# Two attention layers on one core: turning each head's row maxima into a row by VectorE and four transfers, or by two matmuls

## The chip, the cores and the metric

The kernel runs on one core of one Trainium2 chip, as one launch. The metric is device microseconds of that core for the whole launch. Engines are named as in the profile: PE (TensorE matmuls), PEld (its weight loads), DVE (VectorE), ACT (ScalarE), POOL (GpSimd) and SP (SyncE, which here only issues transfers). "ACTq" and "SPq" are the instruction queues of ACT and SP, where transfers are issued. The granted clock is the share of TensorE's 2.4 GHz that it was given.

## The reference, cut to what matters

Two layers, each `x = x + attention(group_norm(x))`, on x of (4, 32, 32, 768): four images of 1024 tokens, 12 heads of 64 channels, with relative position terms added to the scores.

```python
qkv = gn(x) @ Wqkv + b                    # q, k, v per head: 1024 x 64
bias = rel_h[..., :, None] + rel_w[..., None, :]
scores = scale * q @ k.T + bias           # 1024 x 1024 per head
attn = softmax(scores, axis=-1)
x = x + (attn @ v) @ Wproj + bproj
```

## The kernel before, in words

The program is a loop over 8 blocks (2 layers of 4 images, `lb`). A block has three stages: the projections to q, k and v and the position tables; the attention of 12 heads, taken as 6 pairs; and the output projection.

**The pair stage.** A head is cut into 8 steps (`STEPS`), each with 128 of the keys and all 1024 queries. Keys stand on the partitions of a score tile and queries along its free axis, so the maximum of a query's scores can't be had by a reduction of that tile. It is made ahead: for each head the scores are computed a second time, coarsely, with queries on partitions (`max_tile`, L546; 8 tiles per head), DVE reduces each tile to 128 negated maxima (`max_take`, L922), and the 8 columns form `nmax`, 128 partitions by 8. These numbers must then stand as one row of 1024 in partition 7 (`MAX_ROW`) of the four ring tiles that are the moving operand of the score matmuls, so that the product subtracts the maximum by itself.

**The row before the change.** `max_all` (DVE, L927) copies `nmax` four times into `nmax_all` (128 by 32). `max_row` (PE, L551) multiplies it by an identity (`idt`) into partitions 0 to 31 of PSUM bank 4; the fp32 product appears as two matmuls in the trace. `row` (DVE, L933) waits for that, and copies the result (32 by 128) to `rowf` in SBUF. `load_row` is in ACT's program: it waits for `row_ready` and issues one transfer of 16 KB (L787) that writes 32 stretches of 512 B into partition 7 of the four ring tiles of the next head. `scores` (L570, L572) of that head's first step waits for it (`row_loaded`).

**Order of the work.** Everything is written out by hand. In step t of a pair (16 steps: 8 of the even head e = 0, 8 of the odd head e = 1; u = t mod 8), PE works through a string of `ORDER[u]`: S S are the two parts of the scores of step t + 2 (`AHEAD` = 2), M is one max tile of a later head, A, B and C are the products of the probabilities of step t with the values (L585, L586 and, for the low parts, L591). R is `max_row`. The plain order is `SSMABC`, 12 matmuls of 512 columns. R stands in the step u = 3 (`LATE`), and since it writes bank 4, which a max tile also uses, M is moved to the end of that step, waits there for `row_ready`, and comes after B in the next step:

```python
ORDER = ["SSMABC"] * LATE + ["SSARBCM", "SSABMC"] + ["SSMABC"] * 3
```

The max tiles have one PSUM buffer in this stage, so each M waits for DVE's reduction of the one before (`max_taken`). ACT makes two exponentials of each score tile (L779 to `p32`, L782 to the high part of the probabilities), then, at u = 3, issues the row's transfer. DVE, in a step, does: at u = 3 `row`; then `max_take`; at u = 2 `max_all`; `low` (L939, the low part of the probabilities of step t + 2, which needs both exponentials); at t = 3 `recips` (L954, 1/sum of the pair before) and at t = 12 `normalise_pair` (L946). In the last pair of a block there are no more max tiles after the third step of its even head, and DVE and ACT take on statistics and roundings for the next stages instead.

**SP's queue** is one ordered list per pair: among others, the third transfer of bias rows of the even head, the operands of the next odd head's max tiles, then the store of the reciprocals (it waits for `recips`, L352), their two loads (L361), then the whole ring set of the next even head (`load_set`: L311, L314, L306), then the next bias rows of the odd head (L306, from `r_scratch`), which the scores at t = 10 wait for.

**Ahead of the first pair** of a block, the first head's max tiles stand between the value projections; `max_row` of it follows after 12 more matmuls of the last projection, ACT issues the row's transfer before it rounds that projection, and SP issues the first ring set at about the same time.

Of the kernel before, what the change touches and what calls it, by code (L numbers as in the profile page):

```python
# [5 lines left out]
F32 = mybir.dt.float32  # L6
F32R = mybir.dt.float32r
# [4 lines left out]
P = 128  # L12
LAYERS, B, HW, C = 2, 4, 32, 768
S = HW * HW
# [10 lines left out]
STEPS = 8  # L25
# [13 lines left out]
MAX_ROW = 7  # L39
MAX_REL = [slice(1, P, 4), slice(3, P, 4)]  # L40
SET = 4
# [14 lines left out]


LATE = 3
ORDER = ["SSMABC"] * LATE + ["SSARBCM", "SSABMC"] + ["SSMABC"] * 3


def two_layers(nc, x, wqkv, wproj, qk_bias, v_bias, proj_bias, by_row, by_col, code_max, code_score, ident, member, member_t,
               result):
    with ExitStack() as ctx:
        def sb(name, shape, dt=F32):
            return ctx.enter_context(nc.sbuf_tensor(name, shape, dt))

        def sem(name):
            return ctx.enter_context(nc.semaphore(name))
# [14 lines left out]
        R = sb("R", [P, 27 * S], F32R)  # L84
# [51 lines left out]
        bias_rows = attn  # L136
        first_x = attn
        wraw = sb("wraw", [P, 2, CT, WC])
        idt = sb("idt", [P, P])
        rowf = sb("rowf", [SET * STEPS, P], F32R)  # L140
        qkb = sb("qkb", [P, 2 * CT])
        vb = sb("vb", [P, CT])
        projb = sb("projb", [P, CT])
        memb = sb("memb", [P, CT, GROUPS])
        membt = sb("membt", [GROUPS, CT, P])
# [9 lines left out]
        nmax_all = sb("nmax_all", [P, SET, STEPS])  # L155
        rs = sb("rs", [P, 2 * S // P])

        ps = ctx.enter_context(nc.psum_tensor("ps", [P, 8, HALF], F32))
# [6 lines left out]
        consts = sem("consts")  # L165
# [27 lines left out]
        stage_stored = [sem("stage_stored0"), sem("stage_stored1")]  # L193
# [14 lines left out]
        row_loaded = [sem("row_loaded0"), sem("row_loaded1")]  # L208
        max_done = sem("max_done")
        max_taken = sem("max_taken")  # L210
        max_spread = sem("max_spread")
        row_done = sem("row_done")
        row_ready = sem("row_ready")
        sc_done = sem("sc_done")
        probs_ready = sem("probs_ready")
# [42 lines left out]
        def _(sp):  # L258
# [151 lines left out]
                    load_chunk(lb, lb // B, QKV_CHUNKS + 2)  # L410

            load_chunk(0, 0, 0)
            for dst, src in ((memb, member), (membt, member_t), (idt, ident)):
                sp.dma_start(dst[tuple([slice(None)] * len(dst.shape))], src).then_inc(consts, 16)
            load_chunk(0, 0, 1)
            sp.wait_ge(xs_ready, CT)
# [93 lines left out]
        def _(pe):  # L510
# [21 lines left out]
            def max_tile(e, g, n, j, first=False):  # L532
                if j == 0:
                    pe.wait_ge(max_ops[e], 64 * (g + 1))
                if first:
                    if j >= 2:
                        pe.wait_ge(max_taken, STEPS * n + j - 1)
                else:
                    pe.wait_ge(max_taken, STEPS * n + j)
                    if j == 0:  # L540

                        pe.wait_ge(row_ready, n)
                dst = D(1) if first and j % 2 else D(2)
                for half in range(2):
                    ks = slice(half * HALF, (half + 1) * HALF)
                    last = pe.matmul(dst[:, ks], Qm[e][:, j * P:(j + 1) * P], Km[e][:, ks], start=True, stop=True)  # L546
                last.then_inc(max_done, 1)

            def max_row(n):
                pe.wait_ge(max_spread, n + 1)  # L550
                pe.matmul(ps[0:SET * STEPS, 4, 0:P], nmax_all[:, :, :].rearrange("p v t -> p (v t)"), idt[:, :],  # L551
                          start=True, stop=True).then_inc(row_done, 1)

            def scores(e, g, n, u, s, part, guarded=True):
                if part == 0:
                    if u == 0:
                        pe.wait_ge(score_ops[e], 48 * (g + 1))
                        pe.wait_ge(row_loaded[e], 16 * (g + 1 + e))
                    if u in (0, 2):
                        pe.wait_ge(set_loaded[e][u // 2], (48 - 8 * u) * (g + 1))  # L560
                    if u in (4, 6):
                        pe.wait_ge(bias_loaded[e][u // 2 - 2], 16 * (g + 1))
                    if guarded:
                        pe.wait_ge(probs_ready, 2 * s - 2)
                ks = slice(u * P, (u + 1) * P)
                for half in range(2):
                    qs = slice(half * HALF, (half + 1) * HALF)
                    out = D(u % 2)[:, qs]
                    if part == 0:
                        pe.matmul(out, K1[e][:, ks], ring[:, SET * e + u % 4, qs], start=True, stop=False)  # L570
                    else:
                        last = pe.matmul(out, K2[e][:, ks], Q2[e][:, qs], start=False, stop=True)  # L572
                if part == 1:
                    last.then_inc(sc_done, 1)
# [19 lines left out]
            def pair(lb, p, last_pair):  # L594
                g = PAIRS * lb + p
                for t in range(2 * STEPS):
                    e, u = t // STEPS, t % STEPS
                    n, s = 2 * g + e, 2 * STEPS * g + t
                    f = (t + AHEAD) // STEPS
                    part = 0  # L600
                    for what in ORDER[u]:
                        if what in "ABC":
                            values(2 * p + e, n, u, s, "ABC".index(what))
                        elif what == "S":
                            if not (last_pair and f == 2):
                                scores(f % 2, g + f // 2, 2 * g + f, (t + AHEAD) % STEPS, s + AHEAD, part)
                                part += 1
                        elif what == "R":
                            if not (last_pair and e == 1):
                                max_row(n + 1)  # L610
                        else:
                            h = e + (1 if u < LATE else 2)
                            if not (last_pair and h > 1):
                                max_tile(h % 2, g + h // 2, 2 * g + h, (u - LATE) % STEPS)
                    if last_pair and t >= 12:
                        (group_sums, group_spread)[t % 2](lb + 1, (t - 12) // 2)
# [17 lines left out]
                    last = pe.matmul(ps[:, 5, CT * value + c:CT * value + c + 1], membt[:, c, :], gstat[:, 2 * value:2 * value + 1], start=True, stop=True)  # L634
                last.then_inc(norm_pe, 1)

            pe.wait_ge(consts, 48)
            for value in range(2):
                group_sums(0, value)
                group_spread(0, value)  # L640
            with pe.Fori(0, LAYERS * B) as lb:
# [58 lines left out]
                for j in range(CT, QKV_CHUNKS):  # L700
                    pe.wait_ge(ws_ready, CHUNKS * lb + j + 3)
                    for half in range(2):
                        d = 2 * (j - CT) + half
                        if d < 4:
                            pe.wait_ge(lo_staged, NSTAGED * lb + STAGED.index(("k", (2, 3, 5, 4)[d])) + 1)
                        else:
                            pe.wait_ge(v_evac, CT * lb + (1 if d == 4 else 4))
                        for k in range(CT):
                            last = token_group(j % 2, half, k, D(V_PLACE[d]))
                            if d == CT - 1:  # L710
                                last.then_inc(v_dead, 1)
                            elif k == CT - 1:
                                last.then_inc(v_done, 1)
                            if (d, k) in FIRST_MAX:
                                if (d, k) == (3, 4):
                                    pe.wait_ge(max_codes[0], 16 * (lb + 1))
                                    pe.wait_ge(v_evac, CT * lb + 3)
                                max_tile(0, PAIRS * lb, n0, FIRST_MAX[d, k], first=True)
                            if (d, k) == (5, 1):
                                max_row(n0)  # L720

                pe.wait_ge(v_evac, CT * lb + 5)
                pe.wait_ge(score_codes[0], 16 * (lb + 1))
# [44 lines left out]
        def _(act):  # L768
# [15 lines left out]
            def load_row(e, n):  # L784

                act.wait_ge(row_ready, n + 1)
                act.dma_start(R[MAX_ROW:MAX_ROW + 1, SET * e * S:SET * (e + 1) * S].bitcast(F32),  # L787
                              rowf[:, :].bitcast(F32)).then_inc(row_loaded[e], 16)

            def out_half(e, p, g, half):  # L790
                cols = slice(half * HALF, (half + 1) * HALF)
# [122 lines left out]
        def _(dve):  # L914
            for ring_sem, free in ((ws_ready, 2), (lo_ready, 2), (pv_done, PROBS), (out_taken, 2), (y_dead, 1), (y_evac, CT),
                                   (stored, 16), (sum_stored[0], 16), (sum_stored[1], 16), (out_moved, 16), (an_ready, 1),
                                   (stage_stored[0], 16), (stage_stored[1], 16), (row_loaded[1], 16)):
                dve.sem_inc(ring_sem, free)

            def max_take(e, n, j, first=False):  # L920
# [6 lines left out]
                dve.tensor_copy(nmax_all[:, :, :], nmax[:, e:e + 1, :].to_broadcast([P, SET, STEPS])).then_inc(max_spread, 1)  # L927

            def row(e, g, n):
                dve.wait_ge(row_done, n + 1)  # L930

                dve.wait_ge(row_loaded[1 - e], 16 * (g + 1))
                dve.tensor_copy(rowf[:, :], ps[0:SET * STEPS, 4, 0:P]).then_inc(row_ready, 1)  # L933

            def low(u, s):
                dve.wait_ge(probs_ready, 2 * (s + 1))
# [130 lines left out]
                dve.tensor_tensor(dst, D(V_PLACE[d]).rearrange("p (t h c) -> p t h c", t=4, h=4), high,  # L1067
                                  ALU.subtract).then_inc(v_evac, 1)

            dve.wait_ge(consts, 48)  # L1070
            for c in range(CT):
                dve.wait_ge(first_loaded[c], 16)
                x_stats(0, c, first_x)
# [155 lines left out]
```

## Time and profile before

| | |
|---|---|
| median of 3 runs | 4333.98 us (4333.78 to 4340.96) |
| the profiled execution's own time | 4339.94 us |
| its span in the profile | 4338.2 us |
| PE busy | 4117.8 us (95%), 19504 matmuls |
| DVE busy | 2737.6 us (63%) |
| ACT busy | 2088.2 us (48%) |
| mean granted clock | 0.971 |
| transfers | 845.86 MB, mean 195 GB/s |

Busy time of PE is modelled for pipelined matmuls; the distance from the start of one matmul to the next tells more. The row's part of the kernel is small in every sum, and what a step of the pair stage costs is read from its timeline. A row of the timeline has start, length, engine, line, operation, tiles, count, and in brackets how long the engine had been idle and what ended that.

### The profile page before, as it was taken

What the parts mean: (1) busy time and instruction counts of PE and PEld (TensorE: products, weight loads), DVE (VectorE), ACT (ScalarE), POOL (GpSimd) and SP (SyncE); (2) the same over time, 40 slices, a digit from 0 to 9 for tenths busy, and PEclk for the clock granted to TensorE, in tenths of its full rate; (3) what the DMA queues carried; (4) which work ended last, traced back from release to release, by engine and by line L of the source; (5) the groups of instructions that cost most, each with busy time, mean ns of one, the idle gap of its engine ahead of it and who ended that gap; (6) DMA issues with size and microseconds to landing.
All of it is one profiled execution on the core that took longest, in us unless ns stands there. A gap on an engine that the chain in (4) does not pass through costs nothing.

```text
span 4338.2 us, 59725 instructions
## 1 busy us (share of the span) xinstructions
PE 4117.8 (95%) x19504; PEld 3106.7 (72%) x19504; DVE 2737.6 (63%) x2717; ACT 2088.2 (48%) x2248; POOL 363.1 (8%) x119
## 2 busy tenths in 40 slices
PE   6989999899999999999999999999999999999998
PEld 5966689666886668866688666886668766687666
DVE  4368743787437874378643886538854488644885
ACT  2256622566226652266522665327643276423764
POOL 1100021000210002100111001100011000110001
PEclk9999999999999999999999999999999999999998
DMA  6466564665556655666456664566655566555664
GB/s 243 179 214 190 158 228 174 215 189 170 212 189 213 197 162 200 217 204 186 154 218 234 179 197 154 219 218 192 188 168 219 200 196 178 178 225 200 194 186 165
DMA packets 285124, 845.86 MB, mean 195 GB/s; under 512 B 50232, under 2 KB 128824, under 8 KB 263840
## 3 DMA queue, kind: packets, MB, share of 16 engines
q1 hardware_dynamic: 280240, 840.53, 59.2%
q8 instruction: 182, 2.98, 0.3%
q10 hardware_dynamic: 4608, 1.58, 0.1%
q14 instruction: 94, 0.77, 0.1%
HBM read 625.70 MB, written 235.14 MB: 198 GB/s over the span
## 4 chain that ended last, share of the span: by engine, by line
PE 70%; DMA 10%; DVE 7%; issue 6%; SPq 5%; ACT 1%; DVEq 0%; POOL 0%; ACTq 0%; POOLq 0%
PE ps L512 11%; PE ps L513 11%; PE ps L514 11%; DMA R<-r_scratch 7%; PE ps L546 6%; PE ps L585 5%; PE ps L586 5%; PE ps L591 5%; PE ps L570 5%; PE ps L572 5%; PE ps L667 4%; DVE R L939 3%; DMA recips_scratch<-rs 2%; SPq L314 2%; SPq L306 1%
## 5 line engine op out<-in xcount | busy, mean ns | idle before, releaser
L779 ACT ACTIVATE p<-ps 128x1024 f32<-128x1024 f32 x768 | 789.4, 1028 | 788.0 <-PE ps L572 787.2
L922 DVE TENSOR_REDUCE nmax<-ps 128x1 f32<-128x1024 f32 x768 | 937.7, 1221 | 325.7 <-PE ps L546 321.9
L939 DVE TENSOR_TENSOR R<-p,R 128x1024 fp32r<-128x1024 f32 x768 | 949.7, 1237 | 139.4 <-ACT R L782 132.0
L512 PE MATMUL ps<-R 128*128 128x512 f32 (+1 forms) x2880 | 1006.3, 349 | 21.9 <-DVE R L950 10.1
L513 PE MATMUL ps<-R 128*128 128x512 f32 (+1 forms) x2880 | 1001.6, 348 | 0.0
L514 PE MATMUL ps<-R 128*128 128x512 f32 (+1 forms) x2880 | 1001.1, 348 | 0.0
L782 ACT ACTIVATE R<-ps 128x1024 fp32r<-128x1024 f32 x768 | 785.9, 1023 | 0.0
L1147 POOL TENSOR_TENSOR R<-wraw,R 128x1536 fp32r<-128x1536 f32 x97 | 356.2, 3672 | 3739.7 <-ACT R L770 3737.8
L585 PE MATMUL ps<-R,V 128*65 128x512 f32 x1536 | 621.6, 405 | 1.9 <-ACT attn L770 1.9
L512 PEld LDWEIGHTS ps<-R 128*128 128x128 f32 x2880 | 547.0, 190 | 98.2 <-DVE R L950 12.3
L586 PE MATMUL ps<-R,V 128*64 128x512 f32 x1536 | 615.8, 401 | 0.0
L513 PEld LDWEIGHTS ps<-R 128*128 128x128 f32 x2880 | 547.3, 190 | 70.5
L514 PEld LDWEIGHTS ps<-R 128*128 128x128 f32 x2880 | 547.2, 190 | 68.5
L570 PE MATMUL ps<-R 128*128 128x512 f32 x1536 | 497.9, 406 | 76.5 <-DMA R<-r_scratch 73.1
L546 PE MATMUL ps<-R 128*128 128x512 f32 x1536 | 513.7, 417 | 54.3 <-DVE nmax L922 54.0
L572 PE MATMUL ps<-R 128*128 128x512 f32 x1536 | 490.0, 401 | 0.0
L591 PE MATMUL ps<-R,V 128*65 128x512 f32 x1536 | 487.7, 399 | 0.0
L570 PEld LDWEIGHTS ps<-R 128*128 128x128 f32 x1536 | 291.0, 193 | 196.0 <-issue 84.4
L546 PEld LDWEIGHTS ps<-R 128*128 128x128 f32 x1536 | 282.5, 195 | 177.4 <-DVE nmax L922 121.5
L572 PEld LDWEIGHTS ps<-R 128*128 128x128 f32 x1536 | 297.2, 193 | 68.6
L591 PEld LDWEIGHTS ps<-R,V 128*65 128x65 f32 x1536 | 211.8, 138 | 147.8 <-issue 9.0
L586 PEld LDWEIGHTS ps<-R,V 128*64 128x64 f32 x1536 | 211.2, 138 | 139.5 <-issue 9.5
(58 smaller groups left out, 2244.5 us busy)
## 6 DMA issues: line engine op xcount, KB each, us to landing
R<-q_scratch SPq DMA_DIRECT2D x96, 1024.0 KB, 6.8
R<-r_scratch SPq DMA_DIRECT2D x576, 128.0 KB, 5.8
wraw<-in_wqkv SPq DMA_DIRECT2D x74, 768.0 KB, 5.3
q_scratch<-R SPq DMA_DIRECT2D x48, 1024.0 KB, 4.6
k_scratch<-R SPq DMA_DIRECT2D x48, 1024.0 KB, 5.0
r_scratch<-R SPq DMA_DIRECT2D x48, 1024.0 KB, 5.5
R<-k_scratch SPq DMA_DIRECT2D x192, 256.0 KB, 4.3
R<-k_scratch SPq DMA_DIRECT2D x96, 512.0 KB, 6.0
```

The lines of the kernel that those rows point to most:

```text
L512: pe.matmul(out, a[0], b[0], start=first, stop=False)
L513: pe.matmul(out, a[0], b[1], start=False, stop=False)
L514: return pe.matmul(out, a[1], b[0], start=False, stop=last)
L546: last = pe.matmul(dst[:, ks], Qm[e][:, j * P:(j + 1) * P], Km[e][:, ks], start=True, stop=True)
L570: pe.matmul(out, K1[e][:, ks], ring[:, SET * e + u % 4, qs], start=True, stop=False)
L572: last = pe.matmul(out, K2[e][:, ks], Q2[e][:, qs], start=False, stop=True)
L585: pe.matmul(ps[0:HD + 1, 6 + part, :], vh[:, u, :], Ph[u % PROBS][:, qs], start=(u == 0), stop=False)
L586: pe.matmul(ps[0:HD, 6 + part, :], vl[:, u, :], Ph[u % PROBS][:, qs], start=False, stop=False)
L591: last = pe.matmul(ps[0:HD + 1, 6 + half, :], vh[:, u, :], Pl[u % PROBS][:, qs], start=False, stop=(u == STEPS - 1))
L779: act.activation(p32[:, u % 2, :], D(u % 2), ACT.Exp, scale=SCALE).then_inc(probs_ready, 1)
L922: dve.tensor_reduce(nmax[:, e, j:j + 1], D(1) if first and j % 2 else D(2), AX_X, ALU.max, negate=True).then_inc(max_taken, 1)
L939: dve.tensor_tensor(Pl[u % PROBS], p32[:, u % 2, :], Ph[u % PROBS], ALU.subtract).then_inc(lo_ready, 1)
```

## The change

PE's part of the row goes, with its identity, its transfer and its place in the order. DVE transposes `nmax_all` itself, in blocks of 32 by 32: after it partition 32b + i of `turned` holds column i of token block b. A second DVE instruction copies that to `rowf`, now 128 by 32. It is written by four transfers on ACT's queue, one for each 32 partitions, each with 32 stretches of 128 B; `row_loaded` counts 64 where it counted 16. Every step has the order `SSMABC`, and the first max tile of a head waits no more for `row_ready`.

```diff
-ORDER = ["SSMABC"] * LATE + ["SSARBCM", "SSABMC"] + ["SSMABC"] * 3
+ORDER = ["SSMABC"] * STEPS
...
-        idt = sb("idt", [P, P])
-        rowf = sb("rowf", [SET * STEPS, P], F32R)
+        turned = sb("turned", [P, SET * STEPS])
+        rowf = sb("rowf", [P, SET * STEPS], F32R)
...
-            for dst, src in ((memb, member), (membt, member_t), (idt, ident)):
+            for dst, src in ((memb, member), (membt, member_t)):
...
                     pe.wait_ge(max_taken, STEPS * n + j)
-                    if j == 0:
-
-                        pe.wait_ge(row_ready, n)
...
-            def max_row(n):
-                pe.wait_ge(max_spread, n + 1)
-                pe.matmul(ps[0:SET * STEPS, 4, 0:P], nmax_all[:, :, :].rearrange("p v t -> p (v t)"), idt[:, :],
-                          start=True, stop=True).then_inc(row_done, 1)
-
...
-                        pe.wait_ge(row_loaded[e], 16 * (g + 1 + e))
+                        pe.wait_ge(row_loaded[e], 64 * (g + 1 + e))
...
-                        elif what == "R":
-                            if not (last_pair and e == 1):
-                                max_row(n + 1)
...
-                            if (d, k) == (5, 1):
-                                max_row(n0)
...
-                act.dma_start(R[MAX_ROW:MAX_ROW + 1, SET * e * S:SET * (e + 1) * S].bitcast(F32),
-                              rowf[:, :].bitcast(F32)).then_inc(row_loaded[e], 16)
+                to = R[MAX_ROW:MAX_ROW + 1, SET * e * S:SET * (e + 1) * S].bitcast(F32).rearrange("o (t n) -> o t n", n=P)
+                for b in range(P // HW):
+                    rows = slice(b * HW, (b + 1) * HW)
+                    act.dma_start(to[:, :, rows], rowf[rows, :].bitcast(F32)).then_inc(row_loaded[e], 16)
...
             def row(e, g, n):
-                dve.wait_ge(row_done, n + 1)
-
-                dve.wait_ge(row_loaded[1 - e], 16 * (g + 1))
-                dve.tensor_copy(rowf[:, :], ps[0:SET * STEPS, 4, 0:P]).then_inc(row_ready, 1)
+                dve.wait_ge(max_spread, n + 1)
+
+                dve.transpose(turned[:, :], nmax_all[:, :, :].rearrange("p v t -> p (v t)")).then_inc(row_turned, 1)
+                dve.wait_ge(row_turned, n + 1)
+
+                dve.wait_ge(row_loaded[1 - e], 64 * (g + 1))
+                dve.tensor_copy(rowf[:, :], turned[:, :]).then_inc(row_ready, 1)
```

## Rows read from the trace of the kernel before

**Rows 1.** The page: its span, and the chain that ended last by engine.
```profile
span 4338.2 us, 59725 instructions
...
PE 70%; DMA 10%; DVE 7%; issue 6%; SPq 5%; ACT 1%; DVEq 0%; POOL 0%; ACTq 0%; POOLq 0%
```

**Rows 2.** Timeline, steps t = 2 to 6 of the second pair, without weight loads.
```profile
295.68 0.61 PE L570 MATMUL ps<-R 128*128 128x512 f32 x2
...
298.41 0.62 PE L570 MATMUL ps<-R 128*128 128x512 f32 x2
...
300.41 0.28 DVE L933 CAST rowf<-ps 32x128 fp32r<-32x128 f32 x1 [0.43 <-PE ps L551]
...
300.73 0.53 ACTq L787 DMA_DIRECT2D R<-rowf  x1
...
301.65 0.62 PE L570 MATMUL ps<-R 128*128 128x512 f32 x2
301.85 1.23 DVE L922 TENSOR_REDUCE nmax<-ps 128x1 f32<-128x1024 f32 x1 [1.15 <-PE ps L546]
...
302.76 1.03 ACT L779 ACTIVATE p<-ps 128x1024 f32<-128x1024 f32 x1 [1.30 <-PE ps L572]
...
304.12 0.24 DVE L954 RECIPROCAL rs<-rs 128x16 f32<-128x16 f32 x1
...
304.40 0.62 PE L570 MATMUL ps<-R 128*128 128x512 f32 x2
...
306.21 1.15 SPq L361 DMA_DIRECT2D recip<-recips_scratch  x2
...
307.45 0.62 PE L570 MATMUL ps<-R 128*128 128x512 f32 x2
```

**Rows 3.** Groups by line: the row's matmul and DVE's copy of 128 x 32.
```profile
L551 PE MATMUL ps<-idt,nmax_all 128*32 128x128 f32 x192 | 39.0, 285 | 0.0
...
L927 DVE COPY nmax_all<-nmax 128x32 f32<-128x32 f32 x96 | 17.4, 181 | 3.3
```

**Rows 4.** Chain in order of time: the wait for SP's bias rows in that pair.
```profile
312.80 7.72 DMA R<-r_scratch
```

**Rows 5.** Timeline of PE: waits of the scores for transfers, one of each place.
```profile
225.80 1.19 PE L570 MATMUL ps<-R 128*128 128x512 f32 x2 [2.90 <-DMA R<-r_scratch]
...
248.40 0.72 PE L570 MATMUL ps<-R 128*128 128x512 f32 x2 [1.82 <-DMA R<-r_scratch]
...
320.64 0.79 PE L570 MATMUL ps<-R 128*128 128x512 f32 x2 [2.02 <-DMA R<-r_scratch]
...
498.05 0.72 PE L570 MATMUL ps<-R 128*128 128x512 f32 x2 [0.23 <-DMA R<-rowf]
```

**Rows 6.** Waits over the whole span: us in total, times, longest.
```profile
PE ps L570 <- DMA R<-r_scratch: 73.1, 43, 3.0
...
PE ps L570 <- DMA R<-rowf: 2.5, 7, 0.9
```

**Rows 7.** Timeline of weight loads, t = 12 and 13: waits for DVE.
```profile
332.11 0.30 PEld L546 LDWEIGHTS ps<-R 128*128 128x128 f32 x2 [0.38 <-DVE nmax L922]
...
335.51 0.30 PEld L546 LDWEIGHTS ps<-R 128*128 128x128 f32 x2 [0.79 <-DVE nmax L922]
```

**Rows 8.** Timeline of SP, same pair: an issue that was held longer.
```profile
309.99 1.46 SPq L314 DMA_DIRECT2D R<-r_scratch  x1
```

**Rows 9.** Transfers by line over the span: KB each, median us to landing.
```profile
R<-rowf ACTq DMA_DIRECT2D x96, 16.0 KB, 2.3
...
recips_scratch<-rs SPq DMA_DIRECT2D x48, 8.0 KB, 1.5
```

**Rows 10.** Timeline of ACT's queue at the start of the first block's attention.
```profile
217.45 0.58 ACTq L787 DMA_DIRECT2D R<-rowf  x1
```

**Rows 11.** The tile rowf at 217 to 235 us: its one transfer's landing.
```profile
DMA to landing us min/median/max: 6.7/6.7/6.7
```

**Rows 12.** The tile rowf at 480 to 500 us, a block's last pair: likewise.
```profile
DMA to landing us min/median/max: 5.3/5.3/5.3
```

More of the change, by code:

```diff
@@ L58, with two_layers @@
 LATE = 3
-ORDER = ["SSMABC"] * LATE + ["SSARBCM", "SSABMC"] + ["SSMABC"] * 3
-def two_layers(nc, x, wqkv, wproj, qk_bias, v_bias, proj_bias, by_row, by_col, code_max, code_score, ident, member, member_t,
+ORDER = ["SSMABC"] * STEPS
+def two_layers(nc, x, wqkv, wproj, qk_bias, v_bias, proj_bias, by_row, by_col, code_max, code_score, member, member_t,
                result):
@@ L211, in two_layers @@
         max_spread = sem("max_spread")
-        row_done = sem("row_done")
+        row_turned = sem("row_turned")
         row_ready = sem("row_ready")
@@ L635, in group_spread @@
                 last.then_inc(norm_pe, 1)
-            pe.wait_ge(consts, 48)
+            pe.wait_ge(consts, 32)
             for value in range(2):
@@ L916, in _ @@
                                    (stored, 16), (sum_stored[0], 16), (sum_stored[1], 16), (out_moved, 16), (an_ready, 1),
-                                   (stage_stored[0], 16), (stage_stored[1], 16), (row_loaded[1], 16)):
+                                   (stage_stored[0], 16), (stage_stored[1], 16), (row_loaded[1], 64)):
                 dve.sem_inc(ring_sem, free)
@@ L1068, in value_low @@
                                   ALU.subtract).then_inc(v_evac, 1)
-            dve.wait_ge(consts, 48)
+            dve.wait_ge(consts, 32)
             for c in range(CT):
@@ L1216 @@
         "code_score": np.ascontiguousarray(code_score[1::2]),
-        "ident": np.eye(P, dtype=np.float32),
         "member": np.ascontiguousarray(member.reshape(CT, P, GROUPS).transpose(1, 0, 2)) / np.float32(C // GROUPS),
```

## The prediction, made before the changed kernel was run

> **What bounds the kernel now.** I read the page first, for the span and the chain that ended last [rows 1]: PE holds 70% of it, transfers and SP's queue 15% together, DVE 7%, ACT 1%. So PE's own instructions are worth their time, and beside them only waits in which PE is the one who waits. The timeline of a step comes next [rows 2], read from one L570 to the next: a plain step, 295.68 to 298.41, takes 2.73 us for 12 matmuls. The step with R, from 298.41 to 301.65, takes 3.24: 0.51 more. The one after is plain in length (2.75), and the one from 304.40 to 307.45 takes 3.05, since DVE is behind. Then I asked which waits PE has: for SP's bias rows and ring sets, 73.1 us in 43 waits, and 2.5 us in 7 for the row itself [rows 6]. The timeline shows their places [rows 5]: eight at the start of a block (2.90 in the first), seven at the third step of its first pair (1.82), and the other 28 at t = 10 of a middle pair (2.02 in the pair shown). Taking 2.9 and 1.7 for the first two kinds, the 28 have about 73 - 23 - 12 = 38 us, 1.35 each. Last, in the second half of a pair PE waits for DVE's reductions, 0.38 and 0.79 [rows 7].
>
> **PE's part, removed.** The two small matmuls show as 0.285 us each [rows 3], but what they cost is the lengthening of their step, 0.51 us. In the pair stage of a block they stand 11 times (5 pairs with two, the last with one). The twelfth, ahead of the first pair, is hidden: PE then waits 2.90 us for a ring set that SP sends, not for the row [rows 5]. If that cover were gone it would give back another 0.5 us per block.
>
> **M moved forward.** Now DVE stands idle in the step with R: 0.43 us until PE has made the row, then 1.15 until the late max tile is there [rows 2]. After the change the tile is ready before DVE asks: the four score matmuls and M take 6/12 of a step, so M is done at about 298.41 + 1.4 + 0.2 = 300.0. DVE is free for the row at 300.41 - 0.43 = 299.98.
>
> **DVE's part, added.** No transposition is in the trace. Its bounds are the copy of as many elements, 0.18 us [rows 3], and, if it passed over them twice, double the copy of the old row, 0.56 [rows 2]. I take 0.2, nearest the copy, since that has the same shape of 128 x 32; then 0.18 for the second copy, and some 0.05 for the wait between (L927 waited 3.3 us in 96 times, which is less): 0.45, against 0.28 now. The Trainium skill (page "VectorE: DVE Perf Modes", section "The three transpose paths") gives 311 ns for 128 x 128 bf16 on VectorE; no run here shows that, and by it the transposition of a quarter of the columns would lie within my bounds. So the row is ready at 300.45, and the first reduction of the next head starts then instead of at 301.85: 1.35 us earlier. Behind it in DVE's order stand the low part and at t = 3 the reciprocals, which move from 304.12 to about 302.8.
>
> **ACT's part, added.** One issue takes 0.53 us [rows 2]; SP's two equal issues L361 took 1.15 for both, so four take about 2.3 to 2.5 us. ACT's queue starts them near 300.5 while the engine still computes, and is free at about 302.9. The next exponentials would by then have been ready at 302.3 (they start at 302.76 now, 0.5 later for R). So they start 0.6 late, once per head, and ACT, which works about 2.0 of 2.75 us in a step, has made that up in the next. DVE's low part of that step waits with them. At t = 3 this meets slack; at t = 11 it is followed by the normalisation at t = 12, and PE's next M waits. I take 0.8 us there for the present 0.38 + 0.79. The ends: 0.2 if the exponentials don't come late at all, and 3 if the issues are held as in rival A.
>
> **SP's queue.** No instruction of it changes but the identity's transfer at the start, which I cost at nothing beside the loads around it. But its order hangs on the reciprocals: store, loads (306.21), ring set, then the bias rows from 312.80, which land 7.72 us later [rows 2, 4] and end PE's wait at 320.64 [rows 5]. With the reciprocals 1.3 us earlier, I let this chain land 1.2 us earlier. PE gets to t = 10 earlier by 0.51 + 0.3. In a pair with a wait of over 0.4 us the chain decides, so the first half of a middle pair gains 1.2; bounds 0 (the ring set is limited by what the DMA engines move) and 2.1 (the wait is gone, too).
>
> **The row's transfers.** 512 B stretches become 128 B ones, four issues in place of one. In a quiet queue one lands in 2.3 us; the reciprocals' store, of 128 stretches of 64 B, even in 1.5 [rows 9]. So the last of four lands at 300.5 + 1.9 + 2.3 = 304.7, and is needed at t = 6, at 306.7 or later: hidden by 2 us. Under load it isn't: 6.7 us at the start of a block [rows 11], 5.3 in its last pair [rows 12]. At the start one transfer is issued at 217.45 [rows 10]; the first of four would be issued near 217.0, so that the fourth lands near 217.0 + 1.9 + 6.7 = 225.6, where the scores start at 225.80 anyway, and a small excess goes into the next wait, 1.82 at 248.40 [rows 5]: nothing. In the last pair the scores now start at 498.05 after 0.23 of waiting for the row; with a fourth issue 1.9 later they start about 1.5 later. ACT has little to spare there, so I take +0.9 per block and no gain from R.
>
> **The sum**, per block: four middle pairs, each -1.2 in the first half and -0.51 - 0.1 (R, and M's waits 1.17 to about 0.8, less a quarter us that ACT's delay can cost elsewhere) in the second, -1.8: -7.2. The first pair: two R and 0.3 of waits: -1.3. The last: +0.9. Together -7.6, times 8: -61 us. The profiled execution took 4339.94 (span 4338.2), the median of the runs is 4333.98; a difference of 61 carries over: 4273, and I say 4275.
>
> **Rivals.**
> *A, slower: the issues are held on ACT.* The mechanism is ACT's queue at u = 3: one issue of SP took 1.46 us with its queue full [rows 8]. At that price four take 5.8 us, the exponentials at u = 4 start 4 us late instead of 0.6, the low part and the reduction behind it late too, and the M two steps on waits about 3 us. In 80 heads that is +250: about 4520. It decides from about 0.9 us per issue, where the wait has grown to the 0.75 us per head that the rest saves. Against it: 96 issues of L787 in the same surroundings, all near the 0.53 of [rows 2], and SP's long one had a full ring set ahead of it in its own queue. Chance 0.10.
> *B, the wait at t = 10 stays.* The ring set and rows are then limited by the moving of data and not by their issue, the middle pairs' first halves gain nothing: 32 x 1.2 = 38 less, about 4313. For it: 7.72 us for one set of bias rows [rows 4] says that much stands ahead. Against: those transfers also start earlier. Chance 0.12.
> *C, the small stretches land late.* Where the queue is loaded, the four transfers take turns with the large ones, and the row lands not 1.9 but some 5 us later in the last pair (one more loaded landing) and past the cover at the start: 8 x (4 + 1.5) = +44, about 4320, and up to 4345 if each of the four adds its own. The Trainium skill (page "DMA: Bandwidth & Descriptors", section "Specifications") has transfers below 512 B read and rewrite what they touch, which speaks against this change; the 1.5 us of the 64 B stretches [rows 9] shows no such loss in a quiet queue, the loaded case no row shows. Chance 0.08.
> *D, more.* The waits at t = 10 and for M nearly vanish: another 28 x 0.6 + 32 x 0.7 = 39: about 4235. Chance 0.12.
>
> **The numbers.** Forecast 0.58. About 0.2% (8.7 us) is what a measurement of this kernel can tell from no change. Faster: forecast 0.58, D 0.12, B 0.09, C 0.03: 0.82. Same: rest of B 0.03 and part of C 0.04: 0.07. Slower: A 0.10 and the far end of C 0.01: 0.11. The range, 4238 to 4332, takes in D nearly whole, B, and the near part of C, and leaves out A.
>
> **What would show it.** L551 gone; steps at u = 3 and 4 of 2.75 us; a transposition and a copy of about 0.2 us each; 384 issues of L787's line near 0.53; the wait of the scores for r_scratch down from 73 us to 45 or so; L954 about 1.3 us earlier after the step's start; the wait for rowf in the last pair up to about 2 us in each block. I would be wrong if the exponentials behind the four issues start over 1 us late, if the wait at t = 10 grows by what PE gains, or if the row lands past t = 6 in middle pairs.

## The result and the profile after

The changed kernel takes 4303.83 us (median of 6 runs, 4291.44 to 4313.91), the kernel before 4334.19 (6 runs, 4328.83 to 4347.49). The ratio is 0.9923, with a 95% interval of 0.9899 to 0.9946: faster by 0.8%, some 30 us. Forecast were 4275 in a range of 4238 to 4332: the right side and in the range, but half of the gain that was forecast is missing.

The page of the changed kernel, its span and chain, to be held against [rows 1]:

```profile
span 4302.4 us, 59548 instructions
...
PE 70%; DMA 8%; DVE 7%; issue 6%; ACT 4%; ACTq 2%; SPq 2%; DVEq 0%; POOL 0%; POOLq 0%
```

Transfers and SP's queue hold less of the chain, 10% for 15%, and ACT with its queue holds 6%, where it had 1%. ACT has become something that others wait for.

Groups by line of the changed kernel: busy us, mean ns of one, idle before and what ended it.

```profile
L766 ACT ACTIVATE p<-ps 128x1024 f32<-128x1024 f32 x768 | 789.0, 1027 | 756.6 <-PE ps L564 612.2 <-DVE R L931 133.6 <-issue 7.2
...
L543 PE MATMUL ps<-R 128*128 128x512 f32 x1536 | 505.8, 412 | 68.4 <-DVE nmax L911 68.3
L562 PE MATMUL ps<-R 128*128 128x512 f32 x1536 | 502.4, 409 | 82.9 <-DMA R<-rowf 57.2 <-DMA R<-r_scratch 24.9 <-ACT R L769 0.3
...
L921 DVE STREAM_TRANSPOSE turned<-nmax_all 128x32 f32<-128x32 f32 x96 | 19.6, 204 | 0.0
L925 DVE CAST rowf<-turned 128x32 fp32r<-128x32 f32 x96 | 17.5, 182 | 11.6
```

The wait of the scores (L562) for SP's bias rows fell from 73.1 to 24.9 us, and the wait for the row rose from 2.5 to 57.2 [rows 6]. The transposition takes 204 ns and the copy 182.

The timeline of t = 3 to 5 of the second pair. [rows 2] shows the same pair before; there t = 3 begins at 298.41, here at 295.86:

```profile
297.35 0.20 DVE L921 STREAM_TRANSPOSE turned<-nmax_all 128x32 f32<-128x32 f32 x1
...
297.69 0.18 DVE L925 CAST rowf<-turned 128x32 fp32r<-128x32 f32 x1
...
297.80 1.23 DVE L911 TENSOR_REDUCE nmax<-ps 128x1 f32<-128x1024 f32 x1
...
297.90 2.46 ACTq L777 DMA_DIRECT2D R<-rowf  x4
...
298.61 0.63 PE L562 MATMUL ps<-R 128*128 128x512 f32 x2
...
300.09 0.25 DVE L946 RECIPROCAL rs<-rs 128x16 f32<-128x16 f32 x1
...
300.52 1.02 ACT L766 ACTIVATE p<-ps 128x1024 f32<-128x1024 f32 x1 [1.61 <-DVE R L931]
...
301.40 0.62 PE L562 MATMUL ps<-R 128*128 128x512 f32 x2
...
302.50 1.22 DVE L931 TENSOR_TENSOR R<-p,R 128x1024 fp32r<-128x1024 f32 x1 [1.07 <-ACT R L769]
```

DVE goes from the row straight into the reduction. Behind them the four issues hold ACT's queue from 297.90 to 300.36, and the next exponential starts at 300.52. The profile puts its idle 1.61 us down to DVE's L931, which is not what it waited for: L931 was done at 300.17, and the queue was the last. All 133.6 us in the group of L766 above are of that kind. DVE then stands idle for 1.07 us before its low part. Idle time is not yet lateness, since ACT is idle for some 0.8 us in every step. Measured from the start of its own step's scores, and taken as the mean over the 32 middle pairs, this exponential begins 1.95 us after them, where a plain step has 1.12: it is 0.83 us late. At t = 12 it is 0.75 us late.

In the second half of the pair shown, the same, followed by the normalisation:

```profile
325.26 1.03 ACT L766 ACTIVATE p<-ps 128x1024 f32<-128x1024 f32 x1 [1.98 <-DVE R L931]
...
327.24 1.23 DVE L931 TENSOR_TENSOR R<-p,R 128x1024 fp32r<-128x1024 f32 x1 [1.45 <-ACT R L769]
...
328.38 1.22 DVE L938 TENSOR_TENSOR attn<-attn,recip 128x1024 f32 x1
...
330.79 0.72 PE L543 MATMUL ps<-R 128*128 128x512 f32 x2 [1.26 <-DVE nmax L911]
```

ACT is idle for 1.98 us, DVE for 1.45, and PE waits 1.26 at the max tile of t = 14. This pair is one of the worse ones: the mean of that wait over the middle pairs is 0.81. Before, the weight loads of two max tiles waited 0.38 and 0.79 here [rows 7]; these stand in t = 13 and t = 14.

PE's waits for the row, at a block's start and in its last pair, as [rows 5] has them of before:

```profile
228.07 1.19 PE L562 MATMUL ps<-R 128*128 128x512 f32 x2 [4.57 <-DMA R<-rowf]
...
490.13 0.99 PE L562 MATMUL ps<-R 128*128 128x512 f32 x2 [3.08 <-DMA R<-rowf]
```

Landing of the four transfers in that last pair, for 5.3 of the one before [rows 12]:

```profile
DMA to landing us min/median/max: 5.2/5.7/6.2
```

Each lands about as late after its own issue as the single one did. But the last is issued 1.8 us after the first, and then takes the longest.

The long wait has a second price. Here are two windows of that last pair, the wait and the step behind it. A row has the window, its length, the busy time of PE, PEld, DVE, ACT and POOL with the number of instructions, then the granted clock, the DMA engines' busy share and GB/s:

```profile
487.05:490.13 3.08, 0.00 (x1) 0.01 (x1) 2.00 (x2) 2.72 (x3) 0.29 (x1) 1.00 0.45 163
490.13:494.10 3.97, 3.97 (x10) 2.50 (x11) 1.40 (x3) 1.94 (x2) 3.18 (x1) 0.57 0.49 131
```

The same step before, from the scores at 498.05 to the next:

```profile
498.05:500.45 2.40, 2.40 (x11) 1.66 (x12) 1.51 (x2) 2.40 (x3) 0.57 (x1) 1.00 0.35 125
```

PE stood still for 3.08 us, and the step behind that was run at 0.57 of the full clock, for most of it at 1.2 GHz, and took 3.97 us instead of 2.40.

**The stages.** From the starts of the first score matmul of every step (L570 before, L562 after) follow the mean lengths per block, in us. "Start" is from a block's first scores to the first pair; "last pair" goes up to its last scores, "rest" from there to the next block's first scores.

```
                          start  first pair  middle pair (of 4)  last pair   rest
before                     13.8        49.7                47.9       37.9  242.0
changed                    14.2        46.5                46.5       40.6  244.1
changed minus before       +0.4        -3.2        -1.47 (-5.9)       +2.7   +2.1
forecast                      0        -1.3        -1.8  (-7.2)       +0.9      0
```

Together -3.8 for the forecast -7.6 us per block. The 3.8 that are missing, times 8, are 30 us: 14 in the last pairs, 11 in the middle pairs, 5 in the other three columns.

### The profile page after: what moved, and what is told of

Its sections match the earlier page's. It is cut to its first block, busy times and chain, and to the rows that moved or that the text cites. A ratio compares the mean times of both kernels' runs of the same rounds, so it can differ in the third digit from the quotient of the medians.

```text
span 4302.4 us, 59548 instructions
## 1 busy us (share of the span) xinstructions
PE 4069.9 (95%) x19312; PEld 3117.7 (72%) x19312; DVE 2736.0 (64%) x2813; ACT 2084.7 (48%) x2248; POOL 362.9 (8%) x119
## 4 chain that ended last, share of the span: by engine, by line
PE 70%; DMA 8%; DVE 7%; issue 6%; ACT 4%; ACTq 2%; SPq 2%; DVEq 0%; POOL 0%; POOLq 0%
PE ps L512 11%; PE ps L513 11%; PE ps L514 11%; PE ps L543 6%; PE ps L562 6%; PE ps L564 5%; PE ps L577 5%; PE ps L578 5%; PE ps L583 5%; PE ps L656 4%; DMA R<-r_scratch 4%; ACT R L769 3%; DMA R<-rowf 2%; DVE R L931 2%; DVE nmax L911 2%
## 5 line engine op out<-in xcount | busy, mean ns | idle before, releaser
L766 ACT ACTIVATE p<-ps 128x1024 f32<-128x1024 f32 x768 | 789.0, 1027 | 756.6 <-PE ps L564 612.2
L931 DVE TENSOR_TENSOR R<-p,R 128x1024 fp32r<-128x1024 f32 x768 | 941.6, 1226 | 248.5 <-ACT R L769 238.9
L562 PE MATMUL ps<-R 128*128 128x512 f32 x1536 | 502.4, 409 | 82.9 <-DMA R<-rowf 57.2
L562 PEld LDWEIGHTS ps<-R 128*128 128x128 f32 x1536 | 294.4, 195 | 203.5 <-issue 87.0
```

The costliest lines, as they stand in the source:

```text
L931: dve.tensor_tensor(Pl[u % PROBS], p32[:, u % 2, :], Ph[u % PROBS], ALU.subtract).then_inc(lo_ready, 1)
```

## The experiments

All ratios are to the kernel before on the same chip. Its median there was 4330 to 4349 us, so only ratios are compared. The lengths of steps and the waits come from one profiled execution of each kernel, which can lie off the median of its runs (e7's took 4268.42 us for a median of 4288.60, e1's 4358.10 for 4372.61); so the ratios say what a variant is worth, and the steps say where. "Step 14" is the mean from the start of the scores at t = 14 to those at t = 15 in the middle pairs: 3.40 us before, 3.82 in the changed kernel; "last 5" is the same from t = 5 to t = 6 in last pairs: 2.84 and 5.15. A "middle pair" is 47.92 and 46.45.

**e1, the four transfers alone**, in the kernel before:

```diff
-                act.dma_start(R[MAX_ROW:MAX_ROW + 1, SET * e * S:SET * (e + 1) * S].bitcast(F32),
-                              rowf[:, :].bitcast(F32)).then_inc(row_loaded[e], 16)
+                for b in range(P // HW):
+                    part = slice(b * HW, (b + 1) * HW)
+                    act.dma_start(to[:, :, part], rowf[:, part].bitcast(F32)).then_inc(row_loaded[e], 16)
```

> The kernel before, with PE's matmuls and the old order of the steps, but its row written by four transfers (32 stretches of 128 B each, a quarter of the columns) in place of one. Theory 1 (the four transfers took back half of the forecast gain, by landing late where the queues are loaded): the waits of the scores for rowf grow from 2.5 us to 40 to 60 us in 16 places (block starts and last pairs), and the time is 25 to 50 us longer than before, ratio 1.006 to 1.012. Theory 2 (the transfers cost nothing, the gain was smaller because what PE saved is given back in other waits): ratio 1.000 within 0.2%, waits for rowf under 10 us.

Measured: 1.0089 (1.0065 to 1.0112). Waits of the kernel with four transfers in the old order:

```profile
PE ps L570 <- DMA R<-rowf: 49.8, 16, 4.1
PE ps L570 <- DMA R<-r_scratch: 35.1, 31, 2.0
```

The transfers alone make the kernel slower by 0.9%, and theory 2 falls. Where: last 5 is 4.71 for 2.84 and the rest 244.7 for 242.0. A middle pair doesn't suffer at all (47.69), step 14 hardly (3.49), though the exponential at t = 12 is 0.64 us late here too. The likely reason is that late max tiles keep that stretch long already (3.40 before), so that ACT's delay adds little; no run isolates that. The profiled execution was the fastest of six, and its stages account for some 20 of the 39 us of the medians.

**e2, the old places of the max tiles**, in the changed kernel:

```diff
-ORDER = ["SSMABC"] * STEPS
+ORDER = ["SSMABC"] * LATE + ["SSABCM", "SSABMC"] + ["SSMABC"] * 3
```

> The changed kernel with the old places of the max tiles (SSABCM at u = 3, SSABMC at u = 4) and nothing of R. If moving M forward is worth what the prediction says (reciprocals 1.3 us earlier, and with them the bias rows that end the wait at t = 10), the wait for r_scratch goes back from 25 us to over 40 and the time is 20 to 40 us above that of the changed kernel, ratio to before 0.998 to 1.002. If only R's own length was worth anything, the ratio stays at 0.992.

Measured: 0.9980 (0.9966 to 0.9993), and 43.9 us of waits for r_scratch for 24.9. A middle pair has 47.21 us, 0.76 more than in the changed kernel. So the order of the steps is worth 25 us, though no instruction goes with it: 0.9980 less 0.9923 is 0.6% (0.3 to 0.8 with both intervals). R's own length shows in the steps at u = 3, 3.25 us before and 2.75 here: 0.5 us in 88 steps, 44 us. The runs bear that out: e2 is e1 with DVE's transposition in place of R (and of the max tile's wait for R), and it is 1.1% (47 us) faster. The way from the kernel before to the changed one is thus +39 us for the four transfers, -47 for R, -25 for the order.

**e3, one transfer**, of 128 stretches:

```diff
-                for b in range(P // HW):
-                    rows = slice(b * HW, (b + 1) * HW)
-                    act.dma_start(to[:, :, rows], rowf[rows, :].bitcast(F32)).then_inc(row_loaded[e], 16)
+                act.dma_start(to, rowf[:, :].bitcast(F32)).then_inc(row_loaded[e], 16)
```

> The changed kernel with one transfer of 128 stretches of 128 B in place of four of 32; the stretches land in a different order, so the maxima stand at the wrong queries, at the same cost. Theory 1a (the number of issues matters: 0.6 us each on ACT's queue, and the last one lands 1.9 us later): waits for rowf under 10 us, second halves of pairs shorter, 4304 - 45 = about 4260, ratio 0.983. Theory 1b (the number of stretches matters, each taking its turn with the large packets): waits for rowf stay at 40 to 57 us, ratio 0.988 to 0.992. Theory 2 (the transfers are free): 0.992.

**e4, a quarter of the row:**

```diff
-                for b in range(P // HW):
+                for b in range(1):
```

> The changed kernel with only the first of its four transfers; three quarters of the maxima are left out. It is the floor for what can be had from the transfers. Theory 1: waits for rowf near nothing, ratio 0.982, as for the one transfer or a little less. Theory 2: 0.992.

Measured: e3 0.9804 (0.9786 to 0.9822), e4 0.9782 (0.9759 to 0.9805). Both ratios are a little below the 0.983 and 0.982 of theory 1; e3's wait for the row, 15.5 us, is longer than its 10. Step 14 is 3.08 us in both. The groups of the scores and the exponentials with one transfer of 128 stretches:

```profile
L766 ACT ACTIVATE p<-ps 128x1024 f32<-128x1024 f32 x768 | 788.9, 1027 | 719.5 <-PE ps L564 719.5
...
L562 PE MATMUL ps<-R 128*128 128x512 f32 x1536 | 501.1, 408 | 85.4 <-DMA R<-r_scratch 69.8 <-DMA R<-rowf 15.5
```

ACT's 133.6 us behind its own queue are gone, and the wait for the row is down to 15.5. The number of stretches is the same as in the changed kernel, the number of issues is one in place of four: that difference is 1.2% of the time, more than the change gained. A quarter of the bytes and stretches gives 0.2% beyond it, which is within the two intervals. Part of that is in the last pair: last 5 is 4.39 in e3 and 3.14 in e4, where the one transfer of the first block landed in 7.2 and 5.3 us. With a loaded queue the size of the transfer thus counts; stretches and bytes were not told apart, as e4 has a quarter of both. The r_scratch waits of 69.8 us are no loss: they hold those of block starts and first pairs again (37 waits in all), since there the ring set is once more what lands last.

**e5, the four issues on POOL:**

```diff
-                    if u == LATE and not (last_pair and e == 1):
-                        load_row(1 - e, 2 * g + e + 1)
...
+                pool.wait_ge(v_dead, CT * lb + 2)
+                for h in range(HEADS):
+                    load_row(h % 2, HEADS * lb + h)
```

(with the same four transfers in POOL's program, ahead of its rounding of the first output weights. DVE's wait for the landing of the row before is dropped; what it has from the scores of that head already implies it.)

> The changed kernel with the four transfers of each row issued by POOL, which is idle in the pair stage, in place of ACT. Theory 1, as the first four runs left it (three more issues on ACT delay the exponentials by 1.9 us and lengthen the step t = 14 of a middle pair from 3.1 to 3.8 us; their late landing costs the rest at block starts and in last pairs): step t = 14 near 3.1 us, as with one issue, waits for rowf as before the move or longer, since only the issuing queue changes; 20 to 30 us less than the changed kernel, ratio to before 0.985 to 0.989, if POOL's transfers land no later than ACT's. Rival (step t = 14 is longer because of where the row lands or what DVE does, not because of ACT's queue): step t = 14 stays at 3.8 us, ratio 0.992.

**e7, the issues spread over two steps of ACT** in the second half of a pair:

```diff
                     if u == LATE and not (last_pair and e == 1):
-                        load_row(1 - e, 2 * g + e + 1)
+                        load_row(1 - e, 2 * g + e + 1, range(2) if e else range(4))
+                    if u == LATE + 1 and e and not last_pair:
+                        load_row(1 - e, 2 * g + e + 1, range(2, 4))
```

> The changed kernel; at t = 11 ACT issues two of the four transfers, and the other two a step later, behind the next exponentials. Theory 1 (ACT's queue delays the exponentials): step t = 14 of a middle pair falls from 3.8 to 3.3 us or so, 32 times 0.5 is 16 us less than the changed kernel, ratio 0.988 to 0.990, and no new wait for rowf. Rival: step t = 14 unchanged, ratio 0.992.

Measured: e5 0.9839 (0.9814 to 0.9864), e7 0.9872 (0.9851 to 0.9892), both a little more gain than expected. Step 14 is 3.06 and 3.08, as with one issue, so it is ACT's queue and nothing about the data that lengthened it. Spreading 32 rows' issues took a middle pair from 46.45 to 45.66. In e7 the four issues at t = 3 are still together, the exponential at t = 4 is still 0.76 us late, and the first half of the pair is as long as in the changed kernel (28.60 us in both): there the delay meets slack. The late landing in last pairs stays in both, with last 5 at 5.17 and 5.80. (e7 changes nothing there, so that 5.80 for 5.15 is how far two executions can differ in this place.) The group of the scores with POOL's issues:

```profile
L562 PE MATMUL ps<-R 128*128 128x512 f32 x1536 | 502.5, 409 | 94.0 <-DMA R<-r_scratch 39.1 <-DMA R<-rowf 29.3 <-issue 25.1
```

Here a reader can be misled: the row seems to be waited for in 29.3 us only. The other 25.1 have no releaser in the profile. By the timeline 21.7 of them are eight waits at the scores of t = 6 in last pairs, where the row is needed; the other two stand in middle pairs.

**e6, the next image held back** until the row has landed in the last pair:

```diff
                     sp.wait_ge(copied, 16 * (lb + 2))
                     sp.sem_inc(gate, 1)
+                    sp.wait_ge(row_loaded[1], 64 * (g + 2))
+                    sp.sem_inc(gate, 1)
                     sp.dma_start(xT[:, :, :], ...
```

> The changed kernel; in the last pair of a block SP holds the load of the next image (3 MB) until the four transfers of the row have landed. If the late landing there is due to that load, the wait for rowf in last pairs (2.7 us in 8) is gone and landing falls from 6 to about 2.5 us. The image then lands some 5 us later, and DVE's statistics wait for it: the time may even be 10 to 30 us longer. If the landing is late for another reason (four transfers as such), the wait stays at 2 us or more.

Measured: 0.9945 (0.9926 to 0.9965), not told apart from the changed kernel. The rows' landing in the first block's last pair, and two waits of the whole span, with the image held back:

```profile
DMA to landing us min/median/max: 1.7/1.8/1.8
```

```profile
DVE stats L982 <- DMA images<-state_scratch: 55.8, 8, 7.9
...
PE ps L564 <- DMA R<-rowf: 34.6, 8, 4.7
```

The DMA engines' busy share around the issues is 0.02, where it was 1.02 in the changed kernel. The four land in 1.8 us, last 5 is 2.43, the step behind it 2.33 at the full clock in all eight blocks, and the eight waits for the row that are left are those at block starts. The load of the image is the cause of the late landing there. But a last pair is longer by 3.0 us than in the changed kernel (43.6 for 40.6): the wait went to DVE's statistics, 55.8 us in 8 (0.9 in the changed kernel).

**e8, two issues on ACT and two on POOL**, at the same time, with a semaphore for each:

```diff
+                for b in range(2):
+                    act.dma_start(to[:, :, rows], rowf[rows, :].bitcast(F32)).then_inc(row_hw[e], 16)
...
+                for b in range(2, 4):
+                    pool.dma_start(to[:, :, rows], rowf[rows, :].bitcast(F32)).then_inc(row_loaded[e], 16)
```

> The changed kernel with two of a row's four transfers issued by ACT and two by POOL at the same time. ACT then issues for 1.2 us in place of 2.5, and the last transfer is issued 1.2 us earlier. Theory 1: step t = 14 of a middle pair near 3.1 us as with one issue, waits for rowf down from 57 us to 30 or so in 16 places (1.2 to 1.5 us less in each), ratio to before 0.979 to 0.984, below both of the kernels that only move or spread the issues. Rival (under load the landing is set by the number of packets alone): step t = 14 as said, but waits for rowf stay at 50 us or more, ratio 0.984 to 0.987.

**e9, the changed kernel again:**

> The changed kernel as it is, on the same chip as the run with halves, as a control: ratio 0.990 to 0.995 as before, waits for rowf 50 to 60 us, step t = 14 near 3.8 us. If the ratio comes out elsewhere, the ratios of the other variants are to be read with that much doubt.

Measured: e8 0.9800 (0.9783 to 0.9816), 4245.09 us beside 4330.38 of the kernel before; e9 0.9921 (0.9900 to 0.9941). The control repeats the first ratio, with waits for the row of 59.1 us and 3.77 in step 14. With halves, a middle pair has 45.26 us, step 14 is 3.08, and last 5 is 4.35. It leaves out no part of the computation and is the fastest such version here: 2.0% below the kernel before and 1.2% below the changed one. Its waits for the row fell to 15.2 us, half of what was expected: only the eight in last pairs are left, while at block starts it is the ring set again that lands last. Its groups of the exponentials and the scores:

```profile
L768 ACT ACTIVATE p<-ps 128x1024 f32<-128x1024 f32 x768 | 788.6, 1027 | 699.4 <-PE ps L566 698.1 <-DVE R L932 1.3
...
L564 PE MATMUL ps<-R 128*128 128x512 f32 x1536 | 499.6, 407 | 69.7 <-DMA R<-r_scratch 53.6 <-DMA R<-rowf 15.2 <-ACT R L771 0.6
```

## Why the prediction came out as it did

**R removed: right.** The steps at u = 3 lost their 0.5 us (3.25 to 2.76, mean of the middle pairs).

**M forward and the chain behind the reciprocals: right in mechanism and sign.** L954 began 5.71 us after its step's start (304.12 less 298.41), and now 4.23 (300.09 less the start of t = 3, a plain step ahead of 298.61 at 295.86). That is 1.5 earlier, for 1.3 forecast (whose own times for the reduction, 301.85 less 300.45, give 1.40, not 1.35). From the first scores of a middle pair to those at t = 10 it takes 28.6 us, for 29.8: 1.2 less, as forecast. This refutes rival B, by which the first half would have gained nothing. The wait for SP's rows fell further than the forecast 45, from 73.1 to 24.9 us, but not for this reason alone. By the timeline 34.8 us of it before were at block starts and in first pairs, and only 0.5 are left there, because the row, and no more the ring set, lands last at the start. At t = 10 it fell from some 38 to 24. e2 shows what the order is worth.

**DVE's part: right.** 204 and 182 ns for 0.2 and 0.18. The Trainium skill's figure for a transposition of four times the columns (page "VectorE: DVE Perf Modes", section "The three transpose paths", 311 ns for bf16) lies above the 204 ns of this trace. The forecast had a quarter of the columns within its bounds by it. A quarter of 311 is 78 ns, an estimate from the Trainium skill's figure, and lies below the bound of 0.18 as well as below the 204 ns measured with fp32.

**ACT's part: right mechanism, its cost too small.** The forecast had 2.3 to 2.5 us for four issues (measured 2.5, the mean in middle pairs), and the exponentials 0.6 us late (measured 0.83 and 0.75). It had ACT make that up in the next step, and ACT does: the exponential after the late one begins 1.14 us behind its scores, for 1.12 in a plain step. What failed is the price at t = 11: 0.8 us of waits for the present 0.38 + 0.79 and a quarter us elsewhere, 0.1 us less than before in all. Measured are 0.22 us less in step 13 and 0.42 more in step 14, so 0.2 more, and the difference of 0.3 in 32 pairs is nearly all of the 11 us that are missing there. DVE does not make the delay up: a reduction and a low part fill 2.45 of its 2.75 us, and at t = 12 the normalisation of 1.22 comes on top. Against one issue the step is 0.74 us longer (3.82 for 3.08), 24 us in 32 pairs. Without that a middle pair would have gained 2.3 us (e7: 47.92 to 45.66), more than the 1.8 of the forecast. Of the signs of being wrong that the forecast named, exponentials over 1 us late, the mean doesn't reach it, though single pairs do (the one shown, at t = 12, 1.17).

**The landing in the last pair: the failed term.** Forecast +0.9 per block, measured +2.7, that is 14 us in all. The 1.9 us between first and last issue were right; what was taken too small is what they cost there: PE was 0.5 us earlier, as R is gone, and the last transfer takes 6.2 us instead of 5.3, so that PE waits 2.7 us (the mean of eight) where it waited 0.3. And the forecast had nothing for the clock. The step behind the wait, t = 6, is 2.40 us at a granted clock of 1.00 in all eight last pairs before. In the changed kernel it is 3.5 to 4.4 us at 0.50 to 0.66 in six of them, and 2.4 at 1.00 in the other two. That is 1.1 us per block in the mean, more than half of what was missed here. Where PE waited at most 1.1 us there (before, e4) or not at all (e6), that step has 1.00 in all eight blocks. So the lower clock comes only behind the longer waits, but their length alone doesn't decide it: in the changed kernel it fell behind a wait of 1.98 us and did not behind two of 2.88 and 2.91. The one step that lost its R gave back 0.5 us, which the forecast had not counted. Rival C had priced this at 8 x 4 us more than forecast; it came to 8 x 1.8. Its outcome is thus part of the truth, but its mechanism, each small transfer landing later for taking turns with the large ones, only for the 0.9 us of the last transfer; the rest is the time between issues and the clock. That stretches of 128 B suffer by themselves, as the Trainium skill has it (page "DMA: Bandwidth & Descriptors", section "Specifications", below 512 B a read and rewrite), is hardly seen: such transfers land in 1.8 us in an empty queue (e6), and their median over the changed kernel is 2.1, for 2.3 of the one with 512 B stretches [rows 9]. Those have a quarter of the bytes, though. With the same 16 KB in 128 stretches (e3) the median is 2.7; but e4, with 4 KB in 32, has 2.7 as well, so that the 0.4 more can't be put down to the stretches.

**The block start: the right place, a larger size.** The forecast let the fourth transfer be issued 1.9 us after 217.0 and land at 225.6, in time for the scores. In the first block the issues began at 218.0, took 3.13 us for the four instead of 2.5, and the last landed up to 7.5 us after its issue, for 6.7 of the single one [rows 11]. So the scores wait 4.57 us for the row where they waited 2.90 for the ring set [rows 5] (4.45 and 2.85 in the mean of eight blocks). The excess went into the wait that stood at 248.40, as the forecast had it: of the seven waits there one is left, of 0.46 us. Start, first pair and rest together give -0.7 us per block, for -1.3. In the rest and the start there is also a lower clock. Windows of 4 us around and behind the first scores of the second block, which start at 764.68 before and at 754.69 after:

```profile
764.00:768.00 4.00, 3.31 (x8) 2.62 (x9) 0.36 (x1) 1.42 (x2) 0.00 (x0) 0.61 0.99 285
768.00:772.00 4.00, 1.53 (x5) 0.62 (x3) 2.34 (x2) 2.36 (x3) 0.00 (x0) 0.93 0.88 272
772.00:776.00 4.00, 2.44 (x4) 1.00 (x4) 3.63 (x5) 0.00 (x0) 0.00 (x0) 0.50 1.01 389
776.00:780.00 4.00, 2.76 (x7) 2.04 (x8) 2.41 (x2) 0.00 (x0) 0.00 (x0) 0.50 1.48 593
780.00:784.00 4.00, 4.00 (x15) 2.73 (x15) 2.36 (x2) 2.10 (x3) 0.00 (x0) 0.75 0.79 313
```

```profile
754.00:758.00 4.00, 3.31 (x8) 2.66 (x9) 0.00 (x0) 1.23 (x2) 0.00 (x0) 0.50 1.01 321
758.00:762.00 4.00, 2.52 (x6) 0.97 (x4) 1.35 (x2) 2.54 (x3) 0.00 (x0) 0.50 1.02 315
762.00:766.00 4.00, 1.53 (x3) 0.81 (x4) 3.82 (x4) 0.00 (x0) 0.00 (x0) 0.50 1.29 526
766.00:770.00 4.00, 2.68 (x6) 1.68 (x6) 2.50 (x3) 0.00 (x0) 0.00 (x0) 0.50 1.07 411
770.00:774.00 4.00, 4.00 (x11) 2.37 (x11) 2.67 (x3) 1.94 (x2) 0.00 (x0) 0.54 0.59 240
```

After the longer stall PE has 1.2 GHz nearly throughout (0.50, 0.54); before, it had 2.4 GHz for a part (0.61, 0.93, 0.75) with 0.50 in between. The mean clock is 0.965 for 0.971 over the span. How much of the +2.1 us of the rest the clock makes was not tried by itself; 1.6 us of it are the longer wait at the next block's start.

**The rivals.** A did not come: four issues took 2.5 us in middle pairs, with a median of 0.61 for one. Single ones took up to 1.48, in middle and last pairs, and up to 1.01 at block starts. But its mechanism, ACT's queue, is at work at the normal 0.6 us per issue already, where the forecast gave it next to nothing. D did not come either: the waits at t = 10 did not vanish. e4, at 0.978, reaches its size in another way. The time came out within the range, but in the part that was meant for B and C, and neither came as told: the missing 30 us are costs taken too small in the last pairs, in the middle pairs and at the block starts.

## What to carry to other kernels

An idle share is not slack: ACT was busy for 48% of the time, and yet three more issues of 0.6 us on its queue, between two instructions that a chain needs, cost 24 us, and together with their later landing 50. Count the issues of a small transfer, not its bytes, and look for a second queue to issue half of them from. A wait of PE can cost more than its length: in last pairs, the step behind a wait of 2.7 us ran at 0.50 to 0.66 of the clock in six of eight blocks, 1.1 us more in the mean. When an order written by hand has a bend for the sake of one small instruction, price the bend too: here the instruction cost 44 us of steps, and straightening the order was worth another 25.

## What was not expected of the hardware

The issue of a transfer took no longer for 128 stretches than for 32: where a row has one transfer, the median was 0.48 us for 128 stretches (e3), and 0.53 for 32, of 128 B (e4) as of 512 B (before). Of four in a row the median is 0.61 (the changed kernel). POOL's issues took 0.50 us and its transfers landed in 1.9 (the median in e5), as ACT's did (1.9 in e1, 2.1 in the changed kernel): for these small transfers either engine served. And with two issues on each of the two queues at once (e8), the last pair's landing (up to 6.5 us) was not shorter than from one queue; what was won there was the time between issues.
